# Second attention: seven value tiles wait in their own buffers for their stores, and the preparation joins the block of the pairs

### What is the reference?

```python
q = input_embeds @ Wq.T + bq
k = input_embeds @ Wk.T + bk
v = input_embeds @ Wv.T + bv
...
q, k = _apply_rope(q, k)
scores = jnp.einsum('bhqd,bhkd->bhqk', q, k) * scale
attn = jax.nn.softmax(scores, axis=-1)
out = jnp.einsum('bhqk,bhkd->bhqd', attn, v)
out = out.transpose(0, 2, 1, 3).reshape(B, S, NUM_HEADS * HEAD_SIZE)
return out @ Wo.T + bo
```

### What does the change do?

The values get nine buffers instead of six: the two raw buffers (`raw`) and the place of the first sine table (`sin_first`, within `Wo32`) join. The semaphores of the stores are shared by some buffers (`lane`). Stores of tiles 0 to 8 are issued at once; the seven others (9 to 15) stay in buffers, and their stores are issued in the order 10, 11, then, after the loads of the second head, 12, 13, 9, 14, 15. Tiles 13 and 15 are evicted by VectorE. The product of the value bias with the output weights comes after half the tiles. The two blocks are one, so the engines no longer meet between them, and the waits for the buffers move into the first pair: ScalarE waits for the stores of tiles 12 and 13 at k = 0 and 2, VectorE for those of tiles 9, 10 and 11 at k = 0, and GpSimd for these too before it converts the output weights. In the experts two semaphores are made one. The arithmetic is the same.

```diff
-        vp = [A.prob[0], A.prob[1], A.OT[0][:, :], A.OT[1][:, :], T1[0][:, :], T1[1][:, :]]
-        buf = [0, 1, 2, 3] * 3 + [4, 5, 2, 3]
-        uses = lambda i, t: sum(x == i for x in buf[:t])
+        vp = [A.prob[0], A.prob[1], raw[0][:, :], raw[1][:, :], A.OT[0][:, :], A.OT[1][:, :], T1[0][:, :], T1[1][:, :],
+              sin_first]
+        buf = [0, 1, 4, 5, 2, 3, 0, 1, 4, 8, 6, 7, 2, 3, 5, 4]
+        lane = [0, 1, 2, 3, 4, 4, 5, 5, 5]
+        uses = lambda i, t: sum(lane[x] == lane[i] for x in buf[:t])
+        by_vector = (13, 15)
+        at_once = 9
+        kept = [10, 11, 12, 13, 9, 14, 15]
...
+        out, out_v = sem("out"), sem("out_v")
+
+        def store(eng, t):
+            b, kt = t // QT, t % QT
+            if t in by_vector:
+                eng.wait_ge(out_v, by_vector.index(t) + 1)
+            else:
+                eng.wait_ge(out, sum(x not in by_vector for x in range(t + 1)))
+            eng.dma_start(v_dram[b, kt].rearrange("p h c -> p (h c)"), vp[buf[t]]).then_inc(st[lane[buf[t]]], 16)
...
+        def prepare_tensor(pe):
...
+                if i == NT:
+                    pe.wait_ge(r_free, 8 + 1)
+                    pe.wait_ge(ld, 96)
+                    for h in range(HB):
+                        ins = nc.tensor.matmul(PS[:, 6, 0:E], bvt[:, h:h + 1].broadcast_to([DB, P]), Wo[0:DB, h, :],
+                                               start=h == 0, stop=h == HB - 1)
+                    ins.then_inc(ob_ready, 1)

+        def prepare_scalar(act):
+            for t in range(NT):
+                if t in by_vector:
+                    continue
+                act.wait_ge(mm, t + 1)
+                if buf[t] in buf[:t]:
+                    act.wait_ge(st[lane[buf[t]]], 16 * uses(buf[t], min(t, at_once)))
+                if buf[t] >= 6:
+                    act.wait_ge(r_free, 9)
+                if buf[t] in (6, 7):
+                    act.wait_ge(parts_ready[buf[t] - 6], 1)
+                nc.scalar.activation(vp[buf[t]], flat(PS[:, 2 * (t % NB):2 * (t % NB) + 2, :]),
+                                     ACT.Copy).then_inc(out, 1)
...
+            for t in by_vector:
+                dve.wait_ge(mm, t + 1)
+                dve.wait_ge(st[lane[buf[t]]], 16 * uses(buf[t], min(t, at_once)))
+                nc.vector.tensor_copy(vp[buf[t]], flat(PS[:, 2 * (t % NB):2 * (t % NB) + 2, :])).then_inc(out_v, 1)
...
         def _(sp):
-            for i in range(4):
-                sp.wait_ge(st[i], 32)
+            for t in range(at_once):
+                store(sp, t)
+            for i in (0, 1, 2, 3, 4):
+                sp.wait_ge(st[lane[i]], 16 * uses(i, QT))
             load_v(sp, 0)
+            have_qk(sp, 0, 0)
+            for t in kept[:2]:
+                store(sp, t)
             load_qk(sp, 1, 0)
-            for i in range(6):
-                sp.wait_ge(st[i], 16 * uses(i, NT))
+            for t in kept[2:]:
+                store(sp, t)
 
             def body(it, first, last):
                 if last:
@@ -1368,12 +1376,19 @@
                 sp.wait_ge(A.s_ready, it * 16 + 16)
                 hold(sp, held)
                 load_qk(sp, 1, it + 1)
+                if first:
+                    for i in (0, 1, 2, 3, 4, 6):
+                        sp.wait_ge(st[lane[i]], 16 * uses(i, NT))
             each_pair(sp, body)
 
         @block.gpsimd
         def _(pool):
+            prepare_gpsimd(pool)
             for j in range(2):
                 split_v(pool, j, 0)
+            pool.wait_ge(ob_sum, 2)
+            pool.wait_ge(st[lane[8]], 16 * uses(8, NT))
+            nc.gpsimd.tensor_copy(Wo32[:, :, :], Wo[:, :, :]).then_inc(wo_ready, 1)
 
             def body(it, first, last):
                 if not last:
@@ -1413,8 +1428,12 @@
                 have_qk(pe, (k // QT) % 2, it + k // 16)
 
             sc = lambda it, k: A.scores(it, k, loaded=loaded)
+            prepare_tensor(pe)
+            pe.wait_ge(out_v, len(by_vector))
             sc(0, 0)
             sc(0, 1)
+            pe.wait_ge(out, NT - len(by_vector))
+            pe.wait_ge(ob_sum, 1)
 
             def body(it, first, last):
                 for k in range(16):
@@ -1440,8 +1459,9 @@
 
         @block.scalar
         def _(act):
+            prepare_scalar(act)
             for i in range(2):
-                act.wait_ge(st[i], 48)
+                act.wait_ge(st[i], 16 * uses(i, NT))
             A.exponent(act, 0, 0)
 
             def body(it, first, last):
@@ -1449,12 +1469,13 @@
                     if not last or k < 15:
                         A.exponent(act, it, k + 1)
                     if first and k == 8:
-                        for i in range(2, 4):
-                            act.wait_ge(st[i], 64)
+                        act.wait_ge(st[lane[4]], 16 * uses(4, NT))
                     if k % 4 == 0 and not (first and k <= 4):
 
                         A.output(act, it, k)
                     A.high_parts(act, it, k)
+                    if first and k in (0, 2):
+                        act.wait_ge(st[2 + k // 2], 16 * uses(2 + k // 2, NT))
                     if k < 4 and not last:
                         copy_raw(act, it + 1, k)
             each_pair(act, body)
@@ -1481,15 +1502,15 @@
                                                          rden[:, j, qt:qt + 1], x, ALU.mult, ALU.add)
                 ins.then_inc(proj_add, 1)
 
+            prepare_vector(dve)
             A.maximum(dve, 0, 0)
             A.maximum(dve, 0, 1)
-            for i in range(4, 6):
-                dve.wait_ge(st[i], 16)
-
             def body(it, first, last):
                 for k in range(16):
                     if not last or k < 14:
                         A.maximum(dve, it, k + 2)
+                    if first and k == 0:
+                        dve.wait_ge(st[lane[6]], 16 * uses(6, NT))
                     if k < 4 and not last:
                         cosines(dve, it + 1, k)
                     if k == 3 and not first:

```

More of the change, by code:

```diff
@@ L790, in experts @@
         cT = sb("cT", [P, P], f32)
-        r_ld, r_split, logits, low_logits, routed, exp_ready, cmb_tr, cT_ready, cw_st = (
-            sem(n) for n in ("r_ld", "r_split", "logits", "low_logits", "routed", "exp_ready", "cmb_tr", "cT_ready",
-                             "cw_st"))
+        r_ld_cw_st, r_split, logits, low_logits, routed, exp_ready, cmb_tr, cT_ready = (
+            sem(n) for n in ("r_ld_cw_st", "r_split", "logits", "low_logits", "routed", "exp_ready", "cmb_tr", "cT_ready"))
         wide = lambda a: a.unsqueeze(2).broadcast_to([P, NT, NE])
@@ L811, in _ @@
                 sp.dma_start(W[:, 0, :], d["f_w"][0]).then_inc(w_ld[0], 16)
-                sp.dma_start(rw[:, :], d["router"]).then_inc(r_ld, 16)
-                sp.dma_start(bias[:, :], d["ebias"].broadcast_to([P, NE])).then_inc(r_ld, 16)
-                sp.dma_start(rank[:, :], d["rank"].broadcast_to([P, NE])).then_inc(r_ld, 16)
+                sp.dma_start(rw[:, :], d["router"]).then_inc(r_ld_cw_st, 16)
+                sp.dma_start(bias[:, :], d["ebias"].broadcast_to([P, NE])).then_inc(r_ld_cw_st, 16)
+                sp.dma_start(rank[:, :], d["rank"].broadcast_to([P, NE])).then_inc(r_ld_cw_st, 16)
                 for i in range(1, NX):
@@ L820, in _ @@
                 split(pool, 0)
-                pool.wait_ge(r_ld, 48)
+                pool.wait_ge(r_ld_cw_st, 48)
                 nc.gpsimd.memset(words(rwz[:, :, :]), 0.0).then_inc(r_split, 1)
@@ L835, in _ @@
             sp.wait_ge(cT_ready, 1)
-            sp.dma_start(cw_dram.rearrange("t e p -> (t e) p"), cT[:, :]).then_inc(cw_st, 16)
-            sp.wait_ge(cw_st, 16)
+            sp.dma_start(cw_dram.rearrange("t e p -> (t e) p"), cT[:, :]).then_inc(r_ld_cw_st, 16)
+            sp.wait_ge(r_ld_cw_st, 64)
             for i in range(NE):
@@ L1248, in attention_b @@
                              flat(A.probs[:, :, :]).rearrange("p (t e) -> p t e", e=E))
[L1251 to L1336, removed]
@@ new lines, in attention_b, with prepare_gpsimd @@
+        out, out_v = sem("out"), sem("out_v")
[6 more added lines that the diff above has]
+            eng.dma_start(v_dram[b, kt].rearrange("p h c -> p (h c)"), vp[buf[t]]).then_inc(st[lane[buf[t]]], 16)
+        NB = 3
+        mm, k_done = sem("mm"), sem("k_done")
+        def prepare_gpsimd(pool):
+            pool.wait_ge(r_free, 5)
+            add_parts(pool, 0, 0, 0)
+            load_qk(nc.gpsimd, 0, 0, qk_first)
+            pool.wait_ge(r_free, 9)
+            stage_weights(pool, 1)
@@ new lines, in prepare_tensor, with half @@
+        def prepare_tensor(pe):
+            def half(t, h):
+                if h == 0 and t >= NB:
+                    pe.wait_ge(out, t - NB + 1)
+                x = slice(t * P, (t + 1) * P)
+                o, cs = PS[:, 2 * (t % NB) + h, :], slice(h * C, (h + 1) * C)
+                nc.tensor.matmul(o, xl[:, x], W[:, cs], start=True, stop=False)
```

(37 more changed lines are left out.)

### What did one profiled run look like?

How to read it: one execution, slowest core, us unless ns; L and a number is a source line. 1 busy time by engine, 2 the same in 40 slices (tenths; PEclk the granted TensorE clock), 3 DMA queues, 4 the chain that set the end, 5 groups by cost and what they waited for, 6 DMA issues and landing times. The chain is left out here.

```text
span 1586.7 us, 26298 instructions
## 1 busy us (share of the span) xinstructions
PE 1468.9 (93%) x8162; PEld 1171.3 (74%) x8162; DVE 1321.6 (83%) x2170; ACT 1026.7 (65%) x1764; POOL 551.2 (35%) x508
## 2 busy tenths in 40 slices
PE   5699999959999669999999999999999999689897
PEld 4366566537878548888888888888888888567786
DVE  7877777558888749999999999999999999778796
ACT  5256556635555358878778887778887787355453
POOL 4211212130454234443355433454434540113442
PEclk9899999979999779999999999999999999889999
DMA  4500010020530395334443344443444531204600
GB/s 132 177 21 21 21 31 11 1 100 17 118 80 1 110 284 120 81 79 106 106 106 87 85 102 96 106 101 85 92 105 93 114 84 40 90 10 96 111 9 27
DMA packets 88769, 129.22 MB, mean 81 GB/s; under 512 B 9088, under 2 KB 63488, under 8 KB 88704
## 3 DMA queue, kind: packets, MB, share of 16 engines
q1 hardware_dynamic: 88224, 126.82, 33.2%
q0 software_dynamic: 480, 1.57, 0.5%
HBM read 46.40 MB, written 15.86 MB: 39 GB/s over the span
## 5 line engine op out<-in xcount | busy, mean ns | idle before, releaser
L253 ACT ACTIVATE ab_PTh<-PS 128x512 fp32r<-128x512 f32 x512 | 278.8, 598 | 150.0 <-PE PS L207 148.4
L259 DVE TENSOR_TENSOR ab_PTl<-PS,ab_PTh 128x512 fp32r<-128x512 f32 x512 | 329.1, 684 | 42.7 <-ACT ab_PTh L253 38.3
L233 DVE TENSOR_REDUCE ab_nmax<-PS 128x1 f32<-128x1024 f32 x256 | 310.9, 1215 | 10.1 <-PE PS L195 10.1
L239 ACT ACTIVATE ab_probs<-PS,ab_nmax 128x1024 f32<-128x1024 f32 x256 | 288.2, 1126 | 0.0
L207 PE MATMUL PS<-ident,ab_probs 128*128 128x128 f32 x2048 | 265.9, 273 | 0.5 <-DVE ab_PTl L259 0.3
L207 PEld LDWEIGHTS PS<-ident,ab_probs 128*128 128x128 f32 x2048 | 237.4, 140 | 27.7 <-issue 1.5
L193 PE MATMUL PS<-ab_K,ab_QS 128*128 128x512 f32 x512 | 223.9, 437 | 9.2 <-PEq L1251 7.0
L712 DVE TENSOR_REDUCE pa_NMP<-PS 128x4 f32<-128x512 f32 x288 | 179.1, 683 | 57.1 <-PE PS L592 56.2
L195 PE MATMUL PS<-ab_K,ab_QS 128*128 128x512 f32 x512 | 202.4, 395 | 0.0
L224 PE MATMUL PS<-ab_PTl,ab_V 128*128 128x512 f32 x512 | 201.4, 393 | 0.0
L683 ACT ACTIVATE ca_PT<-PS 128x1024 f32<-128x1024 f32 (+1 forms) x192 | 149.1, 810 | 80.8 <-PE PS L623 78.7
(11 more groups left out here) (210 smaller groups left out, 2601.6 us busy)
## 6 DMA issues: line engine op xcount, KB each, us to landing
e_cw<-cw SPq DMA_DIRECT2D x16, 1024.0 KB, 25.1
ab_K<-ab_rh SPq DMA_DIRECT2D x62, 256.0 KB, 4.3
ab_K<-ab_T SPq DMA_DIRECT2D x62, 256.0 KB, 5.1
ab_T<-ab_raw SPq DMA_DIRECT2D x120, 128.0 KB, 2.3
ab_VS<-v_b SPq DMA_DIRECT2D x16, 512.0 KB, 5.5
ab_QS<-ab_rh SPq DMA_DIRECT2D x31, 256.0 KB, 3.0
ab_QS<-ab_T SPq DMA_DIRECT2D x31, 256.0 KB, 3.7
e_W<-in_f_w SPq DMA_DIRECT2D x20, 384.0 KB, 6.2
```

Of the source, the lines that this page charges most:

```text
L233: nc.vector.tensor_reduce(nmax[:, k % 4:k % 4 + 1], src, AX.X, ALU.max, negate=True).then_inc(A.max_ready, 1)
L239: nc.scalar.activation(prob[k % 2][:, 0:w], flat(bank(k))[:, 0:w], ACT.Exp, bias=nmax[:, k % 4:k % 4 + 1], scale=1.0, **kw).then_inc(A.p_r ...
L253: nc.scalar.activation(part(k, PTh, a, b), src(m, a, b), ACT.Copy).then_inc(A.ph_ready, 1)
L259: nc.vector.tensor_tensor(part(k, PTl, a, b), src(m, a, b), part(k, PTh, a, b), ALU.subtract).then_inc(A.pl_ready, 1)
```

### How fast was the old version?

| | us |
|---|---|
| median of three runs | 1593.27 (1592.76 to 1595.1) |
| time of the profiled execution | 1588.43 |
| its span | 1586.7 |
| TensorE busy | 1468.9 (93%) |
| VectorE busy | 1321.6 (83%) |
| ScalarE busy | 1026.7 (65%) |
| GpSimd busy | 551.2 (35%) |

### Faster or slower?

The kernel needs nearly the same time, 0.22% more.

| | us | to the kernel before |
|---|---|---|
| before, median of 20 | 1593.32 (1591.07 to 1595.1) | |
| changed, median of 20 | 1596.79 (1591.22 to 1600.62) | 1.0022 (95% interval 1.0014 to 1.003) |

The changed kernel is 3.5 us slower. Its profiled execution took 1597.02 us, with a span of 1595.3 us.

A forecast was written before the change was run, and what follows sets the result against it. Bound: DMA work ahead of store 9's landing, 41.0 us less 3.1 and 1.5, 36.4 us, ending at 590.7 or 587 us against the rotation's 590.55 us. Likeliest gain 1.5 us, so 1591.7 us, range 1586.5 to 1596.5 us.

The forecast's parts named there:

- The first score about 8 us earlier: Between layer norm and first pair: transfers end near 572 us, first score near 573 us instead of 581.24 us.
- Most of it given back to VectorE's wait for store 9: At k = 0 VectorE's rotation, due near 582.5 us, waits for tile 9's store, giving back most of the 8 us.
- When that store lands: Store 9, third of the last five, behind value load and second head's loads: lands at 590.7 us, or near 587 us.
- The prediction's sum: DMA work before store 9's landing: 41.0 us less 3.1 and 1.5, 36.4 us; 94% busy from 552 us, ending 590.7 us.
- a better filled queue: Other case for the DMA work ahead of store 9: with the queue better filled it ends near 587 us.
- So the gain is 0 to 3.5 us, likeliest 1.5 us: Net gain expected from the change at VectorE's rotation at k = 0, which ran at 590.55 us before.
- Since the work behind the rotation is ready when it is released: After the rotation at k = 0: following work is ready, the reason given for a gain of 0 to 3.5 us.
- its way to the other side: First steps: store lands at 591 us or later, TensorE's lower clock adds 3 to 4 us, 1597 us; slower 0.20.
- No later wait takes it: After the rotation: no later wait takes the gain; exchanges need only raw copies and a queue nearly drained by then.

### Why was the prediction wrong?

The main cause of the measured outcome: the change starts the first pair 5 us earlier, but makes VectorE wait at its first step (k = 0), before it rotates the next pair's queries and keys, for the store of value tile 9. That store is issued behind six loads for the second head and two other stores, on DMA engines that are already 97 to 98% busy. The wait was 7.88 us, and in its last 5 us no compute engine worked. When the store of tile 9 and the two others that the first steps need were only issued ahead of those loads, the wait vanished and the kernel went from 0.22% slower than before (interval 0.14 to 0.3%) to 0.31% faster (0.19 to 0.43%).

The prediction was 1591.7 us (1586.5 to 1596.5), a gain of 1.5 us; 1596.79 us was measured, a loss of 3.5 us. Below, "from the start" counts from the start of the attention's preparation in each trace (546.96 us before, 553.33 us changed), "in positions of before" takes off the 6.37 us between the two, and the first addition is that of the first head's results to X.

- **The first score about 8 us earlier.** Direction right, size wrong: it came 5.0 us earlier from the start. The last evictions waited for store 8 until 580.91 us, which is 574.5 us in positions of before, and the first head's keys landed about as late (the first score was released by them). The prediction had 572 us: it divided the bytes of the nine stores and the first head's loads by a mean rate and left out the value load, which was issued at 576.31 us, before the ninth store had landed, and ran beside it. The Trainium skill, in DMA: Bandwidth & Descriptors, "Issuing engines are not separate DMA queues", says that transfers started by the different engines end up on the same 16 DMA engines and interleave. The trace agrees: stores of SyncE and loads of GpSimd were in flight together there, and the DMA share was 0.98 from 576 to 582 us. This error did not matter for the end, since VectorE then stood still for 7.88 us anyway.
- **Most of it given back to VectorE's wait for store 9.** Right in its mechanism: with the stores moved ahead of the loads the wait was gone and the kernel 0.31% faster than before; with tile 9 merely counted on another semaphore it was gone too and the kernel 0.15% faster. With store 9 issued last the rotation came 3.0 us later still, but the time (0.28% over before) cannot be told from that of the changed kernel (0.22%). Not most of the gain was given back but all of it and more.
- **When that store lands.** The prediction's sum was 36.4 us of DMA work at 94% busy from 552 us, so 590.7 us, or 587 us with a better filled queue. The work was right to 0.4 us: from the first store to the landing 0.92 of 40 us is 36.8 us. The rotation came at 598.95 us, which is 592.6 us in positions of before, 1.9 us late. Of that, 0.7 us is a later first store (5.7 us from the start, against 5.0 us): TensorE ran at 1.2 GHz for longer in that execution, and so it did in the profile of the kernel before with only the experts' semaphores merged, whose first store comes at 5.7 us too. The rest is the busy share, 92% and not 94%, and the 0.4 us of work.
- **The step that failed: "So the gain is 0 to 3.5 us, likeliest 1.5 us".** The gain was taken as the distance from the landing of store 9 to the 590.55 us at which the rotation ran before. The sum's own 590.7 us gave no gain at all. The gain came from the other bound, 587 us, for a better filled queue, and that bound contradicts the sum: 36.4 us of work from 552 us end at 588.4 us even if the DMA engines are never idle, so 2.2 us was the most that could be gained. In the run the share was 92%, the rotation came at 592.6 us in positions of before, and the landing alone is a loss of 2.0 us.
- **"Since the work behind the rotation is ready when it is released".** Perhaps partly wrong, and the prediction had it only as its way to the other side. After 6.85 us of idleness TensorE resumed at 1.2 GHz: its 128x512 matmuls took 0.62 to 0.80 us up to the one at 603.1 us and mostly 0.39 or 0.40 us after it. From the rotation to the first addition the changed kernel took 37.6 us, before 36.9 us: 0.7 us more. In the run that issued store 9 last it was 38.2 us, and TensorE was granted 0.50 of its clock from 599 to 605 us. But the kernel before with only the experts' semaphores merged took 37.3 us, so half of the 0.7 us may be no cost of the wait. 1597 us, the time named for the other side, is within 0.3 us of what was measured, which is in part luck: it allowed 3 to 4 us for the clock, and the changed kernel's trace shows 0.7 us at most and 2.0 us for the store, 2.7 us in all. The other 0.8 us of the 3.5 us was not settled. Against the profile with only the semaphores merged the loss is 1.6 us at the rotation and 1.9 us at the first addition, so one pair of profiles does not give it closer than by about 1 us.
- **No later wait takes it.** Right: after the first addition both kernels take 748.1 us to the last one.

The strongest rival was the other part of the change, the experts' merged semaphore, because the profile lost 6.4 us before the attention began. Alone it moved the time by 0.03% (interval -0.08 to 0.14%), so those 6.4 us are no cost of the change that the timed runs show.

### What carries over to other kernels?

Freeing an engine from a wait gains only if the wait is not put back a few steps later on the same full resource: count the transfer work that lies ahead of the new wait, and put the stores whose buffers are needed first ahead of loads that are needed late (here the second head's, wanted at step 6). Buffers that share a semaphore wait for the last of their stores, so group by the time at which the landing is needed: the rotation overwrites only the buffers of tiles 10 and 11, yet waited for 9. The Trainium skill, in DMA: Bandwidth & Descriptors, "Why a DMA increments its semaphore by 16 and not by 1", warns that with two transfers in flight on one semaphore a wait for the earlier one can pass before it has fully landed, and advises one semaphore for each transfer in flight. The changed kernel has such a wait: before the value load SyncE waits for a count of 32, meant for the stores of tiles 2 and 3, while the store of tile 8 counts on the same semaphore and is in flight (the load was issued at 576.31 us, ScalarE's wait for store 8 ended at 580.91 us). No run here gives store 8 a semaphore of its own; it should have one before the change is copied. Counting tile 9 on another semaphore took the 7.88 us wait away. When two profiles differ by a fifth of a per cent, line them up at the start of the changed stage before anything is read from them.

### What did the runs show that was not expected?

The start of the attention's preparation, before which only the merged semaphore differs, wanders: 546.96, 550.48, 553.33, 550.18, 550.09 and 550.73 us in six profiles, more than the effect that was to be measured. Why was not settled. The earliest is that of the kernel before, the only one without the merged semaphore, but merged alone it cost nothing in the timed runs. Behind that start the clock of TensorE differs too: the last 128x512 matmul of 0.63 us, its duration at 1.2 GHz, began 2.2 us after the start in the profile of before, 5.2 us after it in that of the changed kernel, and 3.5 to 4.8 us in the four others, and ScalarE's first eviction waited 4.99 us in the first and 5.67 us in the five others. The Trainium skill, in TensorE: Matmul & The Clock Gate, Part 1, says that the number of matmuls at the lower clock varies from run to run of one kernel. These traces, each of another kernel but with the same work at this point, agree: the preparation begins with 6 matmuls at the lower clock in the profile of before and with 13 in that of the changed kernel.

At a DMA share of 1.00 the rate is no constant: 398 GB/s in the last 5 us before store 9 landed in the changed kernel, and 234 GB/s, at 1.01, from 582 to 588 us in the kernel before, while the value load and the second head's loads were in flight. Why was not tried. It is a reason to sum the busy share of like transfers, as was done here, and not their bytes.
